# A transformer block: value rows gathered by GpSimd, and 28 row maxima beside the feed-forward

## What was changed

Five things change. GpSimd gathers the value rows (high and low part, 2 KB each) of 128 tokens with one indirect DMA, four per sequence, from a table `value_rows` of 512 KB that SyncE writes to memory at the start; the products `ev` and their copies by ScalarE go. 28 maxima, not 20, are taken beside the FFN: five for each of its first four parts, two for each of the last four; 35 are left to the attention, three for each of its steps 0 to 4. The banks of TensorE's accumulator are dealt out anew (the FFN's up products use two from its fourth part on, and the maxima there alternate between two). The token numbers are loaded a second time, in order, as 4-byte elements. The first sequence is written out ahead of the loop, with its old number of maxima ahead of the attention (`LEAD_0`).

```diff
-FFN_MAX = MG + 4
-LEAD = FFN_MAX + 1
-ONE_BANK = 12
+FFN_MAX, FFN_FIRST = 28, 5
+LEAD, LEAD_0 = FFN_MAX + 1, MG + 5
...
+        value_rows = nc.dram_tensor("value_rows", (D, 2 * D), F32, kind="Internal").ap()
...
+            sp.wait_ge(idx_ready, 1)
+            sp.dma_start(idx_col_i[:, :], bass.AP(A["idx"].tensor, 0, [[1, P], [P, (B + 1) * NT]]),
+                         allow_slow_non_contiguous=True).then_inc(cols_in, 16)
+            sp.wait_ge(split_h, 2)
+            sp.wait_ge(split_l, ND + 2)
+            for part in range(2):
+                sp.dma_start(value_rows[:, D * part:D * (part + 1)].rearrange("(k p) n -> p k n", p=P),
+                             f32(wvT[part][:, :, :])).then_inc(rows_out, 16)
...
+            def gather_values(idx, at):
+
+                for i in range(NT):
+                    pool.indirect_dma_start(f32(ev_pool[:, 2 * D * i:2 * D * (i + 1)]), None, value_rows,
+                                            bass.IndirectOffsetOnAxis(ap=idx[:, at + i:at + i + 1], axis=0))\
+                        .then_inc(S["ev_made"], 16)
+
             first = seq_waits(pool, 0)
+            pool.wait_ge(cols_in, 32)
+            pool.wait_ge(rows_out, 32)
+            gather_values(idx_col_i, 0)
             inverse_std(first, "tok", 0, 0, 2)
             inverse_std(first, "tok", 1, 2, NT)
+            first("tok_sum", 2)
+            gather_values(idx_col_i, NT)
...
+                    wait("low_sum", 2)
+                    pool.tensor_tensor(pool_mark[:, :], minus_half[:, 0:1], minus_half[:, 0:1], ALU.mult)
+                    gather_values(idx_next, 0)
...
-            tok_values(first, EV_ZERO)
...
-            for i in range(NT):
-                if i >= ND:
-                    first("mix_l", i - 1)
-                ev_product(first, i, EV_ZERO)
             for k in range(NT):
                 att_product(first, k, ATT_FIRST)
-            first("ev_made", NT)
+            first("ev_made", 16 * NT)
+            first("qg_made", NT)
...
-                        if s < LAST:
-                            more_scores(2 if i == 3 and s in (0, 1, 2, STACK) else 0 if (s, i) == (STACK, 0) else 1)
+                        more_scores(s, i)
...
                 for k in range(NH - AHEAD):
-                    next_scores(3 * k)
+                    n = FFN_FIRST * k
+                    next_scores(n)
                     wait("hid_h", k + 1)
                     wait("hid_l", k + 1)
                     for i in range(NT):
-                        if i == NT - 1:
-                            next_scores(3 * k + 1)
+                        if i == 2:
+                            next_scores(n + 1)
                         last = down(k, i)
                     last.then_inc(S["hid_used"], 1)
+                    next_scores(n + 2)
                     up(k + AHEAD, 0, 3)
-                    next_scores(3 * k + 2)
+                    next_scores(n + 3)
                     up(k + AHEAD, 3, 6)
+                    next_scores(n + 4)
                     up_low(k + AHEAD)
...
-                    qg_product(wait_later, 1, 0)
                     wait_next("qk_l", 3)
                     mix_product(wait_later, 0)
-                    qg_product(wait_later, 1, 1)
+                    qg_product(wait_later, 1, 0)
                     wait_next("qk_l", 4)
                     mix_product(wait_later, 1)
-                    for i in range(NT):
-                        if i == NT - 1:
-                            wait("out_made", 2)
-                        ev_product(wait_later, i)
+                    qg_product(wait_later, 1, 1)
```

More of the change, by code:

```diff
@@ L87, in tower_kernel @@
         idx_now = sb("idx_now", [P, NT])
+        pool_mark = sb("pool_mark", [P, 1])
+        idx_next = sb("idx_next", [P, NT], I32)
+        value_rows = nc.dram_tensor("value_rows", (D, 2 * D), F32, kind="Internal").ap()
         hot = sb("hot", [P, 2560], F32R)
@@ L164, in tower_kernel @@
         bank = [pb(f"bank{n}", [P, T])[:, :] for n in range(8)]
-        QG, EV, MIX = (0, 1, 0, 1), (0, 1, 6, 7), (2, 3)
-        ATT_FIRST, TOK_FIRST, EV_FIRST, MIX_FIRST = (4, 5, 6, 7), (0, 1), (0, 1, 0, 1), (0, 1)
-        EV_ZERO = (0, 1, 2, 3)
+        QG, MIX = (0, 1, 0, 6), (2, 3)
+        ATT_FIRST, TOK_FIRST, QG_FIRST, MIX_FIRST = (4, 5, 6, 7), (0, 1), (0, 1, 0, 1), (0, 1)
         ATT, TOK = (3, 4, 5, 3), (4, 3)
@@ L174, in tower_kernel, with max_bank, up_bank @@
         SUM, UP, LOW_SUM = (0, 1, 6, 7), (2, 3, 4), (4, 7)
[L176 to L183, removed]
+        def max_bank(n, lead):
+            if n >= lead:
+                return (4, 5, 3)[(n - lead) % 3]
+            if n == lead - 1:
+                return 5
+            return 5 - n % 2 if lead == LEAD else 4 + n % 3 if n < MG else 4 + n % 2
+        def up_bank(k):
+            return UP[k] if k < 3 else UP[(k - 3) % 2]
         def scoresT_bank(n):
@@ L193, in tower_kernel @@
         ffn_loaded = sem("ffn_loaded")
+        rows_out = sem("rows_out")
         ffn_h, ffn_l, ffn_set = sem("ffn_h"), sem("ffn_l"), sem("ffn_set")
@@ L318, in sequence @@
                     sp.dma_start(A["out"][b, P * i:P * (i + 1), :], h[:, i, :]).then_inc(h_free, 16)
-            with sp.Fori(0, B - 1) as b:
+            sequence(0, True)
+            with sp.Fori(1, B - 1) as b:
                 sequence(b, True)
@@ L391, in sequence @@
                     if more and i == NT - 1:
-                        wait("idx_taken", NT)
+                        wait("idx_taken", NT + 1)
                         wait("sum_done", NT)
@@ L400, in sequence @@
                                            None, ALU.is_equal).then_inc(S["hot_made"], 1)
-            with pool.Fori(0, B - 1) as b:
+                    wait("low_sum", 2)
+                    pool.tensor_tensor(pool_mark[:, :], minus_half[:, 0:1], minus_half[:, 0:1], ALU.mult)
+                    gather_values(idx_next, 0)
+            sequence(0, True)
+            with pool.Fori(1, B - 1) as b:
                 sequence(b, True)
@@ L417, in _, with tok_queries, tok_query @@
                 act.activation(g_mat[0][:, j, :], bank[j][:, 0:D], ACT.Copy).then_inc(g_split_h, 1)
-            def tok_queries(wait):
+            def tok_queries(wait, banks=QG):
                 for j in range(ND):
                     for part in range(2):
-                        wait("qg_sum", 2 * j + part + 1)
-                        act.activation(qgT[part][:, j, :], bank[QG[2 * j + part]], ACT.Copy).then_inc(S["qg_made"], 1)
-            def tok_values(wait, banks=EV):
-                for i in range(NT):
-                    wait("ev_sum", i + 1)
-                    act.activation(ev[:, i, :, :], bank[banks[i]], ACT.Copy).then_inc(S["ev_made"], 1)
+                        tok_query(wait, j, part, banks)
+            def tok_query(wait, j, part, banks=QG):
+                wait("qg_sum", 2 * j + part + 1)
+                act.activation(qgT[part][:, j, :], bank[banks[2 * j + part]], ACT.Copy).then_inc(S["qg_made"], 1)
             def mix_high(wait, j, banks=MIX):
@@ L459, in _ @@
             first = seq_waits(act, 0)
-            tok_queries(first)
+            tok_queries(first, QG_FIRST)
             for j in range(ND):
                 mix_high(first, j)
-            tok_values(first, EV_ZERO)
             def att_high(wait, k, banks):
@@ L481, in _ @@
                 act.activation(part(w[0]), staged(n), ACT.Copy).then_inc(ffn_h, 1)
-            tok_queries(seq_waits(act, 0, 1))
-            tok_values(seq_waits(act, 0, 1), EV_FIRST)
+            tok_queries(seq_waits(act, 0, 1), QG_FIRST)
             for j in range(ND):
@@ L530, in sequence @@
                     turned_high(wait, 1, j)
+                if not more:
+                    wait_next("ev_made", 16 * NT)
                 wait("low1_sum", 1)
@@ L555, in sequence @@
                     qk_high(wait_next, 3)
-                    tok_queries(seq_waits(act, b, 2))
+                    wait_later = seq_waits(act, b, 2)
+                    for part in range(2):
+                        tok_query(wait_later, 0, part)
                     for j in range(ND):
-                        mix_high(seq_waits(act, b, 2), j)
-                    tok_values(seq_waits(act, b, 2))
-            with act.Fori(0, B - 1) as b:
+                        mix_high(wait_later, j)
+                        tok_query(wait_later, 1, j)
+            sequence(0, True)
+            with act.Fori(1, B - 1) as b:
                 sequence(b, True)
@@ L679, in values, with max_of @@
                     v_bias[:, :].rearrange("p (h d) -> p h d", d=HD), ALU.add).then_inc(S["v_made"], 1)
-            def max_of(wait, n, first=False):
+            def max_of(wait, n, lead=LEAD):
                 g = n // MG
@@ L685, in max_of @@
                 wait("scores", n + 1)
-                dve.reduce_max(row_max[:, g % 2, at:at + 1], bank[max_bank(n, first)], axis=AX.X)\
```

(108 more changed lines are left out.)

11 lines of the change are left out of this document (5 added, 6 removed).

## What the kernel has to compute

```python
# token layer: h is (4, 512, 256)
e = one_hot(idx, 256)
K = einsum('ts,bsv->btv', tril(v[rel, 0]), e) @ Wk.T
Q = e @ Wq.T
att = where(causal, einsum('btv,bsv->bts', Q, K), 0.0)
h = einsum('bts,bsv->btv', att, e @ Wv.T) + 0.001
# attention: 16 heads of 16
q, k, v = split(layernorm(h) @ qkv_w.T + qkv_b)
scores = einsum('bnhd,bmhd->bhnm', q, k) / sqrt(16)
h = h + einsum('bhnm,bmhd->bnhd', softmax(scores), v) @ out_w.T + out_b
# feed-forward of width 1024, on layernorm(h)
lt = x[:, 1:17]                       # 16 token rows make two low-rank additions m1, m2
a = gelu(x @ W1.T + scale * x @ m1.T + b1)
out = a @ W2.T + scale * a @ m2.T + b2
h = h + out
```

## Where the time went without the edit

| | before |
|---|---|
| time, median of 3 runs | 505.63 us (505.58 to 507.52) |
| the profiled execution | 501.12 us, its span 499.4 us |
| TensorE busy | 470.5 us, 94% |
| VectorE busy | 333.4 us, 67% |
| ScalarE busy | 276.2 us, 55% |
| GpSimd busy | 63.0 us, 13% |
| the chain that ended last | TensorE 77%, VectorE 7%, DMA 5%, issue 3%, ScalarE 3% |
| 256 row maxima on VectorE (L686) | 164.3 us, 684 ns each |
| 256 exponentials on ScalarE (L503) | 138.4 us, 604 ns each |
| `q_stack<-qk_l`, 128 KB, issue to landing | 5.3 us |
| DMA in the first 40 us | 5.98 MB |

### Its profile

The page is one execution under the profiler, slowest core; times in us unless marked ns, Lnnn a source line. Parts: engine busy times, 40 slices in busy tenths (PEclk is TensorE's granted clock), DMA queues, the critical chain, the costliest instruction groups (busy, mean ns, idle before and its releaser), DMA issues.

```text
span 499.4 us, 8201 instructions
## 1 busy us (share of the span) xinstructions
PE 470.5 (94%) x2664; PEld 329.5 (66%) x2664; DVE 333.4 (67%) x714; ACT 276.2 (55%) x493; POOL 63.0 (13%) x88
## 2 busy tenths in 40 slices
PE   4989699999999999999999999999999999997994
PEld 2977455575778855575778855575778855435784
DVE  3685878745877888745877888744877887714524
ACT  6664247675354377675354377675354377783440
POOL 4128000000300320000300320000300320001200
PEclk9999969999999999999999999999999999999999
DMA  7527114000350234000350234000350234000001
GB/s 222 190 41 87 43 22 66 3 2 22 71 57 1 42 66 64 1 1 21 71 55 0 41 66 64 1 1 21 71 55 0 41 67 65 3 1 2 0 1 42
DMA packets 14836, 21.12 MB, mean 42 GB/s; under 512 B 3168, under 2 KB 7136, under 8 KB 14816
## 3 DMA queue, kind: packets, MB, share of 16 engines
q1 hardware_dynamic: 14816, 20.87, 23.3%
HBM read 5.92 MB, written 2.10 MB: 16 GB/s over the span
## 4 chain that ended last, share of the span: by engine, by line
PE 77%; DVE 7%; DMA 5%; issue 3%; ACT 3%; SPq 3%; POOL 1%; DVEq 1%; POOLq 0%
PE bank L1108 11%; PE bank L1119 10%; PE bank L1033 10%; PE bank L1274 10%; PE bank L1285 10%; PE bank L913 7%; DMA q_stack<-qk_l 4%; PE bank L1014 4%; DVE row_max L686 3%; PE bank L939 2%; PE bank L949 2%; PE bank L997 2%; PE bank L931 2%; PE bank L1198 2%; SPq L270 1%
## 5 line engine op out<-in xcount | busy, mean ns | idle before, releaser
L686 DVE TENSOR_REDUCE row_max<-bank 128x1 f32<-128x512 f32 x256 | 164.3, 684 | 52.1 <-PE bank L1033 51.0
L503 ACT ACTIVATE probs<-bank 128x512 f32<-128x512 f32 x256 | 138.4, 604 | 72.5 <-PE bank L1108 71.9
L1033 PE MATMUL bank<-k_stack,q_stack 80*128 80x512 f32 x256 | 105.6, 420 | 3.8 <-DVE qk_l L670 1.7
L1108 PE MATMUL bank<-q_stack,k_stack 98*128 98x512 f32 x256 | 101.8, 433 | 0.3 <-ACT probs L503 0.2
L1108 PEld LDWEIGHTS bank<-q_stack,k_stack 98*128 98x128 f32 x256 | 46.5, 193 | 58.8 <-ACT probs L503 38.7
L1119 PE MATMUL bank<-probs,v_ext 128*32 128x512 f32 x512 | 69.0, 612 | 0.7 <-ACT probs L503 0.7
L1033 PEld LDWEIGHTS bank<-k_stack,q_stack 80*128 80x128 f32 x256 | 49.8, 195 | 23.8 <-DVE row_max L686 11.5
L1285 PE MATMUL bank<-w_h,hot 128*128 128x272 f32 x256 | 57.1, 289 | 0.0
L361 POOL TENSOR_TENSOR rstd<-var_eps,minus_half 128x2 f32<-128x2 f32 x16 | 11.7, 730 | 259.6 <-DVE var_eps L637 259.6
L1285 PEld LDWEIGHTS bank<-w_h,hot 128*128 128x128 f32 x256 | 43.6, 189 | 1.2 <-ACT hot L538 0.8
L1285 PE MATMUL bank<-w_l,hot 128*128 128x272 f32 x128 | 36.9, 288 | 0.0
(11 more groups left out here) (175 smaller groups left out, 758.5 us busy)
## 6 DMA issues: line engine op xcount, KB each, us to landing
k_stack<-qk_h SPq DMA_DIRECT2D x32, 128.0 KB, 3.9
q_stack<-qk_h SPq DMA_DIRECT2D x32, 128.0 KB, 4.9
k_stack<-qk_l SPq DMA_DIRECT2D x16, 128.0 KB, 4.4
q_stack<-qk_l SPq DMA_DIRECT2D x16, 128.0 KB, 5.3
out_dram<-h SPq DMA_DIRECT2D x16, 128.0 KB, 3.8
probs<-in_idx_dram SPq DMA_DIRECT2D x5, 256.0 KB, 3.3
probs<-in_wqkvT_dram SPq DMA_DIRECT2D x1, 768.0 KB, 6.4
probs<-in_w2T_dram SPq DMA_DIRECT2D x1, 768.0 KB, 9.4
```

Of the source, the lines that this page charges most:

```text
L503: act.activation(probs_ring[:, s % PROBS, i, :], bank[scoresT_bank(n)], ACT.Exp, scale=float(HD) ** -0.5).then_inc(S["exped"], 1)
L686: dve.reduce_max(row_max[:, g % 2, at:at + 1], bank[max_bank(n, first)], axis=AX.X)\
L1033: pe.matmul(bank[max_bank(n, first)], q_stack[0:80, g % SLOTS, at + P * i:at + P * (i + 1)], k_stack[0:80, g % SLOTS, at:at + T], start=Tr ...
L1108: pe.matmul(bank[scoresT_bank(n)], k_stack[0:STK, g % SLOTS, T * i + P * kb:T * i + P * (kb + 1)], q_stack[0:STK, g % SLOTS, T * i:T * (i ...
```

## A guess before measuring

TensorE was taken to bound nearly everywhere, except the first nine attention steps, paced by VectorE's row maxima. Terms -8 - 6 + 9 + 9 gave +4 us, likeliest put at +1 us: 506.5 us, range 496 to 517 us.

## Measured

Slower: a run takes 5.5% more time than it did.

The changed kernel takes 532.26 us (median of 4 runs, 530.79 to 533.92), the kernel before 506.57 us beside it. The ratio is 1.055, 95% interval 1.049 to 1.061: slower. The profiled span is 530.5 us against 499.4 us, 31.1 us more.

A forecast was written before the change was run, and what follows sets the result against it.

The forecast's parts named there:

- The start: At the program's start, value rows gathered behind 5.98 MB of loads and the table's write: 9 us later, all on the chain.
- The value products taken off TensorE: Once per round and at the start, gathering off the chain gives back TensorE's 1.94 us, about 8 us in all.
- The wait for the stack: In attention step 1, maximum 32 needs a stack sharing DMA engines with the gathers: 3 us of waiting per round.
- The eight maxima moved: From attention to FFN: eight steps shorten by about 4.5 us, FFN loses 2.3 us; net about 2 us gained per round.
- strongest way to slower: Gathers hold up the stack 5 us per round instead of 3 and the start costs 12 us: about 514 us.
- likeliest case: Whole kernel: +1 us, as the attention may recover part of the stack's wait; predicted 506.5 us.

## Review

### Why the prediction was wrong

The prediction was 506.5 us with a range of 496 to 517 us; the kernel took 532.3 us, 5.5% more than before. The main cause is GpSimd's gathers: with the one-hot value products put back and no gather at all, but the 28 maxima and everything else of the change kept, the kernel took 508.8 us, a ratio of 1.011 instead of 1.055. They cost at two places, at the start of the program and at each boundary between two sequences: with the first sequence's gather alone replaced by the products the ratio was 1.032, and with only the others moved away from the boundaries (and the unused one for a fifth sequence left out) 1.030. What the forecast had wrong is that the products' time on TensorE would simply be won, what each wait costs in clock, and the price of a changed loop.

**The start, forecast 9 us late.** The size held: the first product that reads the value rows began at 31.08 us instead of 21.47 us. The reason given, the loads and the table's write ahead of the gathers, was the smaller part: the table had landed 0.8 us after TensorE ran out of work, and the four gathers' issue and landing took the other 8.7 us. That 9 us came out is in part luck. What the sum missed is that TensorE, idle for 9.5 us, came back at the lower of its two clock levels (granted clock 0.50, that is 1.2 of 2.4 GHz, from 27 to 37 us), so the first transposed block came 11.0 us late. With the products kept for the first sequence alone that block came at 60.9 us instead of 69.6 us, and the ratio fell to 1.032.

**The value products taken off TensorE, forecast to give back 1.94 us a round.** This is the step that failed in kind: "Gathering off the chain gives that back." The products stood in the time in which the last stack of queries travelled, the one that the scores for maximum 32 need. Two kernels show it, both with 28 maxima and no gather at the boundary. Without the products (gathers moved into the attention) the second sequence's transposed blocks began 2.4 us sooner behind the FFN than with them (no gather at all), and then took 55.5 us instead of 51.9 us, so 2.4 us were won and 3.6 us lost. The first block stood 3.0 to 3.3 us behind the last stack's issue with the products and, at the fourth sequence, 0.9 us without them; with 28 maxima TensorE asks for that stack 2.3 us behind that block (7.2 us before the change), and undisturbed it lands about 5.3 us after its issue. So with the products nothing of 0.8 us or more was left to wait, and without them TensorE stood for 2.0 and 2.3 us ahead of the second and the fourth sequence's maximum 32. With the gathers and the old 20 maxima the second round took 112.2 us, and 112.4 us before, but there TensorE also waited 1.17 us for negated maxima, as it did for 1.09 us in a kernel with the products, so this pair alone doesn't tell what the products' absence gives.

**The wait for the stack, forecast 3 us a round, for gathers that share the DMA engines with it.** TensorE stood for 4.9 and 4.0 us ahead of the second and the fourth sequence's maximum 32 (the transfer landed 6.84 us after its issue where 5.3 us was the median before). With the gathers moved into the attention 2.0 and 2.3 us remained, and the ratio fell from 1.055 to 1.030. So the mechanism was right, and the gathers' own share was 2.9 and 1.7 us; the rest is the missing products'. What the sum left out is the clock: behind the two waits TensorE ran at granted clock 0.50 for 4.6 and 6.3 us, a block every 0.43 us instead of 0.24 us, a weighing in 1.85 us instead of 0.99 us, which at half speed is some 2.3 and 3.2 us more. The gathers make no wait for this stack without the early demand: with them and 20 maxima there was none. The Trainium skill, page "DMA: Bandwidth & Descriptors", section "SWDGE vs HWDGE vs iDMA", says that software and hardware descriptor generation feed different queues of each DMA engine, and that the engine goes round between them. The trace agrees as far as it reaches: between 183 and 188 us the gathers' queue took 49.1% and SyncE's 48.4% of the 16 engines.

**The eight maxima moved, forecast to give 2 us net a round.** Wrong in both terms. With no gather, the second sequence's transposed blocks took 51.9 us instead of 54.2 us, 2.3 us gained where 4.5 us were forecast, and the FFN's down products 26.1 us instead of 23.3 us, 2.8 us lost where 2.3 us were forecast. The sum took an FFN part with five maxima at 4.42 us; one measured 4.56 us in the changed kernel.

**Not foreseen: the first sequence written out ahead of the loop.** The forecast gave this no cost. At the loop's jump back between the second and the third sequence VectorE stood for 7.2 us, waiting for no operand. The kernel before with nothing changed but its first sequence written out had the same gap at 4.7 us, a third round of 118.6 us instead of 112.5 us, and a ratio of 1.008 (1.003 to 1.012). With no loop at all in the changed kernel the gap was gone, though TensorE then waited 5.2 us for the stack at the same place. That it is a fetch of instructions is what the gap's place and the instruction packets beside it point to; no row names it. The Trainium skill, page "Runtime: NRT & Kernel Launch", section "Instruction fetch mechanics", says that a taken branch to a page that is not held stops the engine until that page is fetched by DMA. By that rule, the gap should grow beside other transfers, and the trace agrees: 4.7 and 4.4 us without gathers at the boundary, 4.65 us with them moved away, 7.2, 7.2 and 6.9 us with them there.

In points of the ratio: 2.3 for the gather at the start, 2.5 for those at the boundaries, 0.8 for the sequence written out, each known to about a point. Together they are the whole 5.5 within that error. With all gathers out and the products back 4.4 points went. What is left for the new order of the maxima and for the missing products is within the intervals, and how they share it stays open.

The forecast's strongest way to slower, 5 us of waiting a round and 12 us at the start, was put at about 514 us. Its own terms add up to more: 13 us above the kernel before, near 519 us, or near 516 us from the forecast's likeliest case. Neither reaches 532 us, as the clock behind the waits and the loop are in none of the terms.

### What to carry to other kernels

Work of the bound engine that stands ahead of a transfer's landing is cover for that transfer: before taking it away, read what the engine would wait for next, and how long after its issue that lands. A wait of some microseconds on TensorE is priced with the half clock behind it, here half as much again or more (some 2.3 us on 4.9 us, 3.2 us on 4.0 us). A gather of 1 MB goes where no small transfer is due, and a change of loop structure gets a run of its own.

### What the runs showed of the hardware

Half clock followed an idle time of only 2.0 us on TensorE: in the kernel with the gathers moved, the granted clock was 1.00 from 189 to 191 us, 0.76 in the next 2 us and 0.50 from 193 to 195 us. Without gathers, behind 1.49 us of idle time that ended at 296.46 us, it was 0.50 from 299 to 307 us; in the kernel before, around 1.68 us of idle time that ended at 60.67 us, it was 0.50 from 61 to 70 us. One gather of 128 rows of 2 KB held GpSimd's DMA issue for 0.95 to 1.2 us, with 0.30 us between two, and landed 3.6 us (median) after its issue at the start, 3.7 us (median) inside the attention, and 7.2 us (median) at the boundaries, where it met the stacks and the stores of the output. Writing one sequence out ahead of a loop, with nothing else changed, moved the loop's jump back from no visible cost to 4.7 us.
